# Cross-attention: key sums taken from the value product, division on the turned bank, one root for two norms

**Trace summary.** The page is one execution under the profiler, slowest core; times in us unless marked ns, Lnnn a source line. Parts: engine busy times, 40 slices in busy tenths (PEclk is TensorE's granted clock), DMA queues, the critical chain, the costliest instruction groups (busy, mean ns, idle before and its releaser), DMA issues. The chain is left out here.

```text
span 606.6 us, 16500 instructions
## 1 busy us (share of the span) xinstructions
PE 493.9 (81%) x5675; PEld 370.5 (61%) x5675; DVE 405.9 (67%) x1245; ACT 296.3 (49%) x757; POOL 290.0 (48%) x540
## 2 busy tenths in 40 slices
PE   3879888898898888799999998886599887878650
PEld 2657666666666665467767776664287675766520
DVE  7469899997888877679888988756223232232337
ACT  2665556665555655256656565543233333224137
POOL 6444333334433332012787877677316654655530
PEclk9998999999999999699999999999789889998885
DMA  6534444543556552253333333211343222222149
GB/s 181 105 95 89 73 74 69 118 116 94 105 104 110 103 110 77 50 138 77 81 101 79 102 84 87 74 37 45 113 107 99 83 76 83 82 80 64 40 143 300
DMA packets 96002, 58.30 MB, mean 96 GB/s; under 512 B 24560, under 2 KB 92224, under 8 KB 95920
## 3 DMA queue, kind: packets, MB, share of 16 engines
q1 hardware_dynamic: 74448, 40.00, 28.1%
q10 hardware_dynamic: 16896, 7.34, 6.1%
q0 software_dynamic: 4576, 9.91, 5.0%
HBM read 20.83 MB, written 17.50 MB: 63 GB/s over the span
## 5 line engine op out<-in xcount | busy, mean ns | idle before, releaser
L507 POOL TENSOR_SCALAR veps<-mv 128x2 f32<-128x2 f32 x48 | 11.1, 230 | 155.7 <-issue 107.1
L1277 ACT ACTIVATE probs<-ps 128x512 f32<-128x512 f32 x128 | 73.4, 602 | 16.1 <-PE ps L1657 13.8
L1132 DVE TENSOR_TENSOR eh<-ps,sg 128x256 f32<-128x256 f32 x40 | 17.0, 424 | 85.9 <-ACT sg L1481 54.6
L602 POOL DMA_INDIRECT expert_in<-xn,sloti x64 | 65.5, 1023 | 17.8 <-issue 17.8
L655 POOL DMA_INDIRECT expert_out<-ey,xt x40 | 38.3, 957 | 49.3 <-DVE ey L1139 39.0
L761 DVE TENSOR_REDUCE nmax<-ps 128x8 f32<-128x512 f32 x64 | 42.5, 685 | 20.1 <-PE ps L1592 20.0
L2003 PE MATMUL ps<-wgu,turned 128*128 x160 | 45.4, 409 | 12.4 <-ACT turned L1475 7.5
L1475 ACT COPY turned<-ps 128x512 f32<-128x512 f32 (+1 forms) x43 | 23.8, 555 | 51.6 <-PE ps L1996 26.2
L761 DVE TENSOR_REDUCE mparts<-ps 128x8 bf16<-128x512 f32 x64 | 43.3, 684 | 5.4 <-PE ps L1647 5.2
L1592 PE MATMUL ps<-kbd,qs 96*64 96x128 bf16 x512 | 38.0, 293 | 6.2 <-DMA qs<-part 3.2
L2003 PEld LDWEIGHTS ps<-wgu,turned 128*128 128x128 f32 x160 | 29.3, 204 | 17.1 <-issue 14.5
(11 more groups left out here) (247 smaller groups left out, 1345.5 us busy)
## 6 DMA issues: line engine op xcount, KB each, us to landing
kbd<-part SPq DMA_DIRECT2D x192, 32.0 KB
qs<-part ACTq DMA_DIRECT2D x93, 64.0 KB
xt<-expert_in SPq DMA_DIRECT2D x64, 72.0 KB
qs<-part SPq DMA_DIRECT2D x51, 64.0 KB
ck_scr<-wgu SPq DMA_DIRECT2D x6, 512.0 KB, 2.8
ckbd<-ck_scr SPq DMA_DIRECT2D x16, 192.0 KB, 2.9
kbd<-part SPq DMA_DIRECT2D x48, 64.0 KB
wgu<-in_L_ffn_gate_up_w SPq DMA_DIRECT2D x4, 512.0 KB, 4.2
```

The costliest lines, as they stand in the source:

```text
L602: pool.indirect_dma_start(xs, bass.IndirectOffsetOnAxis(sloti[b % 3][:, n:n + 1], 0), xn3[b % 3][:, n // TOPK, n % TOPK, :], None).then_in ...
L1277: a_.activation(probs[:, 2 * i:2 * i + 2, :], P2[i % 2][:, :].rearrange("p (j q) -> p j q", j=2), ACT.Exp, scale=SCALE).then_inc(s("probs" ...
```

**Old kernel.**

| | before |
|---|---|
| median of three runs | 609.55 us |
| the profiled execution, its own time | 608.45 us |
| its span in the trace | 606.6 us |
| TensorE matmul busy | 493.9 us (81%) |
| VectorE busy | 405.9 us (67%) |
| ScalarE busy | 296.3 us (49%) |
| GpSimd busy | 290.0 us (48%) |

**Computes.**

```python
x = x + attn(_layernorm(x), ...)                     # self, sparse mask
# cross, from h = _layernorm(x) and the context y
q = (h @ Wq + bq).reshape(B, N, NUM_HEADS, HEAD_DIM)
k, v = ...                                           # from y, 64 keys
attn = softmax(einsum('bnhd,bmhd->bhnm', q, k) * scale)
out = einsum('bhnm,bmhd->bnhd', attn, v).reshape(B, N, IMAGE_DIM)
x = x + relu(out @ W1 + b1) @ W2 + b2
# experts, from h = _layernorm(x)
logits = einsum('btc,ec->bte', h, router_w)
top_vals, top_idx = top_k(logits, TOP_K)
x = x + sum of sigmoid(top_vals) * expert(h) + shared(h)
```

**Modification.** The value matrix of each pair of heads gets columns of ones, so that one product gives values and key sums; the odd and even pairs go to separate halves of the bank. ScalarE copies that bank (512 columns) out, TensorE turns it in four transposes, VectorE takes the reciprocals and multiplies, TensorE turns the quotient back in two transposes, and ScalarE copies it. The products for the sums and for the spreading go. The division stands before the routing norm and the first score maximum in VectorE's order. GpSimd computes the roots of the routing norm of b-2 and the cross norm of b+3 with two instructions for both, ahead of the indirect transfers. The cast of the chosen expert numbers goes, and the two comparisons that mark them become one. The cross keys have three buffers instead of two. The zeroing of the value matrix covers half of its columns; the ones are copied in during the self stage.

```diff
...
@@ -154,9 +151,10 @@
         st = sb("st", [128, 2, 6])
-        mv = sb("mv", [128, 2, 2])
-        veps = sb("veps", [128, 2])
-        rstd = sb("rstd", [128, 2])
+        mvs = sb("mvs", [128, 4, 2])
+        vepss, rstds = sb("vepss", [128, 4]), sb("rstds", [128, 4])
+        mv, veps, rstd = mvs[:, 0:2, :], vepss[:, 0:2], rstds[:, 0:2]
+        mv3, rstd3 = mvs[:, 2:4, :], rstds[:, 2:4]
         xn = sb("xn", [128, 2, E])
@@ -184,7 +182,7 @@
         attT = sb("attT", [128, S])
         ckbd = [sb(f"ckbd{i}", [128, PAIRS, 2, M], BF16) for i in range(2)]
-        att_raw = sb("att_raw", [128, S])
+        att_raw = sb("att_raw", [128, 2 * S])
         b2_part = [sb(f"b2_part{i}", [128, E], BF16) for i in range(3)]
...
@@ -223,6 +219,7 @@
         xt = [own[i][:, :] if i < 24 else late[:, SLOT * (i - 24):SLOT * (i - 23)] for i in range(2 * HELD)]
         turned = [sb(f"turned{i}", [128, 2 * 2 * 128]) for i in range(2)]
+        ckbd.append(turned[0][:, :].bitcast(BF16).rearrange("p (j a k) -> p j a k", j=PAIRS, a=2))
         sg = [sb(f"sg{i}", [128, 2, ED]) for i in range(2)]
...
@@ -333,6 +329,10 @@
         CROSS = "B" in phases
+
+        def rooted(b, step):
+
+            return (c_(step), b + 6) if b < B - 5 else (r_(step), b - (B - 5) + 1)
@@ -427,8 +427,8 @@
                             sp.dma_start(cqs[b % 4][16 * i:16 * i + 16, :, :], part[:, k, S * (b % 2):S * (b % 2) + S]).then_inc(c_("got"), 16)
                 sp.wait_ge(w_("ck_put"), 16 * (NP + b))
-                at_least(sp, c_("pair"), 4 * (b - 1))
-                sp.dma_start(ckbd[b % 2][0:KROWS, :, :, :].rearrange("r j a k -> r j (a k)"),
+                at_least(sp, c_("pair"), 4 * (b - 2))
+                sp.dma_start(ckbd[b % 3][0:KROWS, :, :, :].rearrange("r j a k -> r j (a k)"),
                              ck_scr[:, :, :, 2 * M * b:2 * M * (b + 1)].rearrange("i r j n -> (i r) j n")).then_inc(w_("ck_put"), 16)
@@ -501,15 +501,30 @@
             g = nc.gpsimd
-            def rstd_of(s, b, mv=mv, veps=veps, rstd=rstd):
+            def rstd_of(s, b):
                 wait_apart(pool, (s("aggr"), 2 * b + 2), (s("norm"), 2 * b))
-                g.tensor_scalar(veps[:, :], mv[:, :, 1], EPS, None, ALU.add).then_inc(s("veps"), 1)
+                g.tensor_scalar(veps, mv[:, :, 1], EPS, None, ALU.add).then_inc(s("veps"), 1)
                 pool.wait_ge(s("veps"), b + 1)
-                g.tensor_tensor(rstd[:, :], veps[:, :], minus_half[:, :], ALU.pow).then_inc(s("rstd"), 1)
+                g.tensor_tensor(rstd, veps, minus_half[:, 0:2], ALU.pow).then_inc(s("rstd"), 1)
+
+            def cross_and_route_roots(b):
+
+                wait_apart(pool, (r_("aggr"), 2 * (b - 5) + 2), (r_("norm"), 2 * (b - 5)), (c_("aggr"), 2 * b + 2), (c_("norm"), 2 * b))
+                g.tensor_scalar(vepss[:, :], mvs[:, :, 1], EPS, None, ALU.add).then_inc(c_("veps"), 1)
+                pool.wait_ge(c_("veps"), b + 1)
+                g.tensor_tensor(rstds[:, :], vepss[:, :], minus_half[:, :], ALU.pow).then_inc(c_("rstd"), 1)
+
+            def route_roots(b):
+
+                n = b - (B - 5)
+                wait_apart(pool, (r_("aggr"), 2 * b + 2), (r_("norm"), 2 * b))
+                g.tensor_scalar(vepss[:, 2:4], mv3[:, :, 1], EPS, None, ALU.add).then_inc(r_("veps"), 1)
+                pool.wait_ge(r_("veps"), n + 1)
+                g.tensor_tensor(rstd3, vepss[:, 2:4], minus_half[:, 2:4], ALU.pow).then_inc(r_("rstd"), 1)
             g.memset(minus_half[:, :], -0.5).then_inc(w_("began"), 1)
-            g.memset(cvbd_all[:, :, :, :], 0.0).then_inc(w_("zeroed"), 1)
+            g.memset(cvbd_all[:, :, :, 0:16], 0.0).then_inc(w_("zeroed"), 1)
             rstd_of(s_, 0)
...
@@ -558,6 +573,8 @@
                 g.tensor_copy(zero_rows[:, E:E + 2 * NE].bitcast(I32), row_of[:, NT * TOPK:]).then_inc(w_("set"), 1)
                 g.tensor_copy(used[0][:, :], experts[:, NE:2 * NE]).then_inc(w_("set"), 1)
+                g.tensor_copy(cvbd_all[:, :, :, 16:32].rearrange("p b j c -> p (b j) c"),
+                              key_ones[:, 0, 0:16].unsqueeze(1).to_broadcast([128, B * PAIRS, 16])).then_inc(w_("set"), 1)
...
@@ -623,14 +640,15 @@
                 def cross_body(b):
-                    if routed(b - 2):
-                        rstd_of(r_, b - 2, mv3, veps3, rstd3)
+                    if routed(b - 2) and has(b + 3):
+                        cross_and_route_roots(b + 3)
+                    elif has(b + 3):
+                        rstd_of(c_, b + 3)
+                    else:
+                        route_roots(b - 2)
                     if 4 <= b:
                         send(b - 4, 0)
                         send(b - 4, 1)
-                    if has(b + 3):
-                        rstd_of(c_, b + 3)
-                    if 4 <= b:
                         send(b - 4, 2)
...
@@ -685,11 +703,12 @@
             def stats(s, b, arrived, st=st, mv=mv):
                 arrived(b)
+                rooted_before = (s("veps"), b) if s is not r_ else rooted(b - 1, "veps") if b else (r_("veps"), 0)
                 for u in range(2):
                     v.bn_stats(st[:, u, :], X[:, bass.ds(2 * b + u, 1), :].squeeze(1)).then_inc(s("stats"), 1)
                 for u in range(2):
-                    wait_apart(dve, (s("stats"), 2 * b + u + 1), (s("veps"), b))
+                    wait_apart(dve, (s("stats"), 2 * b + u + 1), rooted_before)
                     v.bn_aggr(mv[:, u, :], st[:, u, :]).then_inc(s("aggr"), 1)
@@ -960,15 +979,16 @@
                     v.tensor_tensor(xu, bank[:, :].rearrange("p (t c) -> p t c", t=4), xu, ALU.add).then_inc(h_("x"), 1)
-                def cross_reciprocal(b):
-                    dve.wait_ge(c_("od"), 2 * b + 2)
-                    v.reciprocal(rden[:, 0:64], MISC[:, 0:64]).then_inc(c_("rden"), 1)
-
                 def cross_attended(b):
-                    dve.wait_ge(c_("rden_ps"), b + 1)
-                    at_least(dve, c_("h_ps"), b)
-                    dve.wait_ge(c_("att_raw"), b + 1)
-                    v.tensor_tensor(attT[:, :], att_raw[:, :], ATT_SPREAD, ALU.mult).then_inc(c_("attT"), 1)
+
+                    dve.wait_ge(c_("od_turned"), b + 1)
+                    cells = MISC[:, :].rearrange("p (t m r) -> p t m r", t=2, r=32)
+                    v.reciprocal(rsum[:, :, :, :], cells[:, :, :, 16::D]).then_inc(c_("shares"), 1)
+                    dve.wait_ge(c_("shares"), 2 * b + 1)
+                    at_least(dve, c_("attT_ps"), b)
+                    v.tensor_tensor(rden[:, :].rearrange("p (m t a d) -> p t m a d", t=2, a=2, d=D),
+                                    cells[:, :, :, 0:16].rearrange("p t m (a d) -> p t m a d", a=2),
+                                    rsum[:, :, :, :].unsqueeze(4).to_broadcast([128, 2, S // 32, 2, D]), ALU.mult).then_inc(c_("shares"), 1)
...
@@ -995,31 +1015,25 @@
                         wait_apart(dve, (r_("top"), 2 * b + u + 1))
                         v.max_index(topi[:, u, :], top8[:, 2 * b + u, :], logits[:, u, :]).then_inc(r_("topi"), 1)
+
+                def route_marks(b):
                     dve.wait_ge(r_("topi"), 2 * b + 2)
-                    v.tensor_copy(topf[:, :, :], topi[:, :, 0:TOPK]).then_inc(r_("topf"), 1)
-
-                def route_marks(b):
-                    dve.wait_ge(r_("topf"), b + 1)
-                    for u in range(2):
-                        v.tensor_tensor(onehot[:, bass.ds(2 * b + u, 1), :, :].squeeze(1), number.unsqueeze(1).to_broadcast([128, TOPK, NE]),
-                                        topf[:, u, :].unsqueeze(2).to_broadcast([128, TOPK, NE]), ALU.is_equal).then_inc(r_("onehot"), 1)
+                    v.tensor_tensor(onehot[:, 2 * b:2 * b + 2, :, :], number.unsqueeze(1).unsqueeze(1).to_broadcast([128, 2, TOPK, NE]),
+                                    topi[:, :, 0:TOPK].unsqueeze(3).to_broadcast([128, 2, TOPK, NE]), ALU.is_equal).then_inc(r_("onehot"), 2)
                     dve.wait_ge(r_("onehot"), 2 * b + 2)
                     oh = onehot[:, bass.ds(2 * b, 2), :, :]
                     v.tensor_tensor(both[:, :, :], oh[:, :, 0, :], oh[:, :, 1, :], ALU.add).then_inc(r_("both"), 1)
                 def cross_body(b):
-                    if has(b - 1):
-                        cross_reciprocal(b - 1)
                     if has(b + 3):
                         stats(c_, b + 3, cross_arrived)
-                    if has(b + 1):
-                        row_max(c_, b + 1, 0, 0)
+                    if has(b - 1):
+                        cross_attended(b - 1)
                     if routed(b - 2):
                         route_normalise(b - 2)
                     if has(b + 1):
+                        row_max(c_, b + 1, 0, 0)
                         row_max(c_, b + 1, 0, 1)
-                    if has(b - 1):
-                        cross_attended(b - 1)
                     if has(b + 2):
...
@@ -1402,24 +1415,31 @@
                 def cross_raw(b):
```

(98 more changed lines are left out.)

**Predicted.** Nearly full TensorE and VectorE were taken to bound the cross stage. Of a 0.95 us a body ceiling, half would be lost, leaving 0.47 us, 7 us in all: from 609.5 to about 602 us, range 592 to 611 us.

**Effect.** The change made the kernel slower: the median of ten runs is 619.39 us beside 609.36 us for the kernel before.

The account below looks back on a forecast made before the run.

Parts of the forecast that it names:

- half of the largest gain: Cross stage: half the ceiling expected lost as routing norm and first maximum wait, leaving 0.47 us a body, 7 us in all.
- all that the change was expected to gain at most: Cross stage: ceiling of about 0.95 us a body from VectorE's relief, some 14 us over 15 bodies.
- the cross norm's wait: Cross stage, VectorE: the wait for the root on GpSimd, 0.59 us a body, should vanish with the joint root.
- The reciprocal of half the elements: Cross stage, VectorE: may save about 0.2 us of 0.52.
- The six transposes: Cross stage, TensorE: six transposes are gained, costing about 1.31 us a body.
- TensorE's time for the products that went and the transposes that came: Cross stage: TensorE loses 1.31 and 1.05 us a body, gains about 1.31; net about 1.05 us less.
- The rival that was named: Cross stage: longer division chain, maximum behind, stalls TensorE 1 us a body beyond savings, 624 us; slower by over 2%: 0.04.

**Why the prediction was wrong.**

The main cause of the slowdown is the joint root, GpSimd's one root for the routing norm and the cross norm: it ties the routing norm of one sequence, whose statistics were ready, to the statistics of another sequence that VectorE takes afterwards. With the roots computed apart and all else of the change kept the kernel took 603.1 us instead of 619.4, ratios to the kernel before of 0.9867 (0.9794 to 0.9941) and 1.0131 (1.0086 to 1.0177); 0.9867 / 1.0131 = 0.974, so the joint root costs about 2.6%, some 16 us. The joint root put alone into the kernel before gave 629.75 us, ratio 1.0302.

- **The forecast was 602 us, and the step that failed is the size of the loss set against the gain.** The prediction saw that the routing norm would have to wait for the statistics of another sequence and their root, with the first score maximum, for which TensorE's second scores wait, behind that norm; it allowed half of the largest gain for it, 0.47 us a body or 7 us. The joint root cost 16 us / 15 bodies = 1.1 us a body, more than all that the change was expected to gain at most, 0.95 us. This is net of the cross norm's wait, which the joint root did remove and which is back with the roots apart (7.7 us in 110 us). The one body read in the trace has the same size: the routing root is ready 2.28 us after the aggregates of its own statistics (their mean and variance) where it was ready 1.17 us after them before, 1.11 us later. The mechanism was named and its size was not worked out: half was a guess and came from no row.
- **Why work of VectorE filled only part of the wait.** The root, the norm, its transposes, the logits, the choice of experts and the next output follow each other, and each engine runs its work in the order written. With the first maximum put back ahead of the norm, the wait of the norm fell from 8.6 to 3.3 us in 110 us and TensorE's wait for that maximum from 16.2 to 1.9 us; the kernel took 607.24 us, ratio 0.9965, so the order gave back 1.6%. It did not give back all: TensorE's transposes behind the norm then waited 4.9 us. In the kernel before with the joint root alone the maximum ran first, and in the body read the norm still waited 1.06 us. The Trainium skill, "PSUM — Partial Sum Buffer", section "Engine vs sequencer instructions", calls the queues of ScalarE, VectorE and GpSimd strict FIFO. The trace agrees: the first maximum starts at 337.70 us, behind a norm that waited 0.96 us.
- **Where the joint root's cost comes from.** It is the wait for the second statistics. With the joint root kept and those statistics taken a body earlier the kernel took 602.68 us, ratio 0.9941, 1.9% below the change as made (0.9941 / 1.0131 = 0.981); the joint root was as long as before that move, 1.04 us. The move itself is no gain: with the roots apart it gave 606.84 us, ratio 1.0021, where the roots apart without it stand at 0.9867.
- **The saving on GpSimd had nothing to shorten.** Two instructions fewer in a body left GpSimd idle for 21.9 of 110 us, waiting for the statistics it had been tied to.
- **What was right.** The cross norm's wait of 0.59 us a body is gone (0.0 after). The reciprocal of half the elements saved 524 - 334 = 190 ns where 0.2 us was estimated. The six transposes take 6.7 / 11 + 4.3 / 10 = 1.04 us a body where 1.31 was estimated, so TensorE's time for the products that went and the transposes that came fell by about 1.3 us a body.
- **The rival that was named, the longer division chain with the first maximum behind it, is not the cause.** Both are in the kernel with the roots apart, which is 1.3% faster than before (0.6 to 2.1%). So the rest of the change, the joint root aside, gains about 8 us.
- **The clock adds something.** In the kernel after the granted clock of TensorE left the full 2.4 GHz level in two places between 290 and 400 us. Stretches of 5 us, one line each: time, length, then busy us (count) of TensorE matmul, weight load, VectorE, ScalarE and GpSimd, granted clock, share of DMA, GB/s.

```profile
310.00:315.00 5.00, 2.81 (x27) 2.23 (x27) 3.91 (x17) 3.20 (x8) 2.99 (x7) 1.00 0.13 35
315.00:320.00 5.00, 4.83 (x30) 2.83 (x30) 3.10 (x9) 2.49 (x9) 3.89 (x7) 0.65 0.43 120
...
335.00:340.00 5.00, 3.27 (x35) 2.65 (x33) 3.99 (x13) 2.99 (x9) 3.40 (x4) 1.00 0.20 54
...
355.00:360.00 5.00, 2.84 (x27) 2.23 (x27) 3.60 (x17) 2.79 (x8) 2.73 (x6) 1.00 0.07 19
360.00:365.00 5.00, 4.90 (x31) 3.01 (x32) 3.01 (x8) 2.36 (x9) 3.88 (x7) 0.66 0.42 113
```

Ahead of each fall, in 310 to 315 and 355 to 360 us, matmuls were busy 2.81 and 2.84 of 5 us, beside 3.27 us in 335 to 340 us; the two bodies in which the falls lie took 12.34 and 12.20 us beside a median of 10.65. Their excess, 1.69 + 1.55 us, is 3.2 of the 13.2 us that the 15 bodies lost. The clock fell in the first body and in each of the last three too (mean 0.81 to 0.85), while the kernel before and the one with the first maximum moved were granted 1.00 in all 15.

Most of the joint root's cost is there without the clock. In eight bodies (the second to fourth, seventh, eighth and tenth to twelfth) the change as made and the kernel with the roots apart were both granted 1.00; together these took 84.23 and 77.25 us in the two traces, 0.87 us a body of the 1.1. With the first maximum put back the same eight took 82.02 us, so most of what that move gave back, 12.3 us over 15 bodies, lies in the bodies in which the clock had fallen.

The Trainium skill, "TensorE: Matmul & The Clock Gate", section "HAM oscillation — how this bites in real kernels", tells of a kernel whose waits bring the clock down in every round of its loop; here it fell in some bodies only. No run changed the clock alone, so its part stays a reading of the trace.
- **Left open.** Why early statistics with the roots apart (ratio 1.0021) did worse than late ones (0.9867) was not looked into. The joint root costs the kernel before 3.0% and the changed kernel 2.6%; with these intervals the two do not differ.

**What to carry to other kernels.**

Joining two small instructions saves their engine's time, but both results then come when the later input is there: before joining, compare when each input is ready and what waits for each result. Here the joint root was no slower than two roots once the later statistics were taken a body earlier, and cost 2.6% before that; two roots with the statistics left where they were had the lowest ratio of all, 0.9867. A saving on an engine that waits for its input anyway is no reason for the join.

**What the runs showed that was not expected.**

- GpSimd's root of 4 columns took 1042 ns and that of 2 columns 719 ns, about 160 ns for a column more, while the addition ahead of it took 229 and 243 ns: one of the two instructions that were joined does get longer with its columns.
- VectorE's reciprocal out of the bank took 524 ns for 64 columns and 334 ns for 32, about 6 ns a column; the multiplication of 256 columns took 424 ns.
- What follows the last output of the cross stage, for the most part an expert stage that no kernel here changed, took between 185.3 and 192.3 us in single traces, so a difference of two single spans below 7 us says little.
